# Audio tower: the first up product of the feed-forward moves behind the DFT over the channels, its input turned in the result's PSUM banks

## Chip, cores and metric

One core of a Trainium2 chip. The metric is the device time in microseconds (us) of one execution of the whole program.

## What is computed

Eight sequences of 750 frames by 192 channels pass through three stages; nothing goes from one sequence to another.

```python
# 1. tok: depthwise convolution (7 taps), pointwise product, relu, max over pairs of frames, 2-D DFT, layer norm
h = relu(w_pw @ (depthwise(x, w_dw) + b_dw) + b_pw);  h = max over pairs of frames    # 375 tokens
y = real(fft2(h));  h = layernorm(y) * gamma + beta
# 2. attn (12 heads of 64)
w = layernorm(h) @ w_qkv;  Pi = softmax over tokens(sum of (w / norm over tokens)**2 * temp)
h = h - ((w * Pi) / (1 + sum over tokens(Pi * w * w))) @ w_out + b_out
# 3. ffn with routing
normed = ln(layernorm(h));  scores = sigmoid(normed @ Wr);  routed = the 15% of tokens with the lowest scores
merged = where(routed, attention(normed) @ Wo, (normed + scores * pooled) @ Wm)
g = layernorm(h) + merged;  out = h + g + gelu(ln(g) @ W1) @ W2
```

## The kernel before

The kernel is written by engine, with its instructions in hand-written order and semaphores (`Signal`) between the engines. `pipeline` runs ten steps. A full step works on three sequences at once: the **front** p (stages 1 and 2), the **middle** q = p - 1 (routing, attention and mixing of stage 3) and the **last** r = p - 2 (up and down products of the feed-forward); DVE and ACT also prepare the depthwise convolution of w = p + 1. Step 0 has only a front (`alone`), step 1 a front and a middle (`second`), steps 2 to 7 all three (steps 3 to 6 are a hardware loop), step 8 a middle and a last (`drain`), step 9 a last.

All eight PSUM banks are in use: `xb` (2), `yb` (2) and `zb` (4). `joined(t)` and `frames(t)` name banks: the third tile of the joined values and of the pointwise product share `xb[1]` and `zb[3]` with other work.

PE's order in a full step is: `pointwise(p)`; `forward_up(r, 0)`, the first of six up products, into `yb`; `routed_input(q)` (six transposes of the normed tokens `nr` into `zb`, which wait for `nr_done` and for `n2T_done` of the sequence before); `over_tokens(p)` (DFT over the tokens); `joined_values(q)`; `keys(q, 0)`; `score_sums(q)` (waits for DVE's `scores`); `over_channels(p)` (DFT over the channels; waits for both parts of `zed`); `keys(q, 1)`; `forward_up(r, 1)`; `ranks(q)` (waits for DVE's `less`); `forward_up(r, 2)` and `(r, 3)`; `slots`; `forward_up(r, 4)`; `selected`; `forward_up(r, 5)`; `selected_queries`; `front_input(p)` (transposes of `xh`, waits for all gelus and for DVE); then qkv, attention and down products, `token_out(p)` and, at the end, `forward_input(q)`: the transposes of `n2` into `zb`, which the next step's up products read as `n2T`.

`n2T` has a high part, which ACT copies (L1031), and low parts, which DVE subtracts (L475 and L476 of `stacked_low`). DVE's order round the step's end is: `fifth_norm(q)`, `result(r)`, `third_norm(p)`, `forward_input(q)` (the low parts), `third_norm_end(p)` (waits for POOL's power, L834), then in the next step `pool_pairs`, `block_input`, `routed_input` (low part of `nT`, L588), four of seven depthwise taps less one (six instructions, L392), `scores` (L593 to L596), `block_mix` (L604), `ranks` (L612 to L620), `spectrum_stats`, `slots` (L627) and the norms of the spectrum up to `second_norm` (L469). ACT loads the table of Gelu before the gelus and that of Exp after them (L1084), and then copies `xhT` (L931).

Steps 0, 1 and 8 have products that nobody reads (`idle_products`, L1428, and L1167 ahead of the first `pointwise`).

Of the kernel before, what the change touches and what calls it, by code (L numbers as in the profile page):

```python
# [34 lines left out]
def audio_tower(nc, dram, out):  # L35
# [3 lines left out]
    with ExitStack() as ctx:  # L39
# [247 lines left out]
        def frames(t):  # L287

            return xb[0:P, t] if t < 2 else zb[0:P, 3]

# [68 lines left out]
        def _(dve):  # L359
# [58 lines left out]
            def pool_pairs(b):  # L418
# [3 lines left out]
                for t in range(T):  # L422
                    dve.wait_ge(*relu_done.of(b, t + 1))
                    src = frames(t)
# [173 lines left out]
            def block_mix(b):  # L598

                dve.wait_ge(*z_done.of(b))  # L600
                for k, (t0, t1) in enumerate(((0, 2), (2, 3))):
                    dve.wait_ge(*v_done.of(b, k + 1))
                    src = zb[0:P, 0:2, DV:DV + D] if k == 0 else joined(2)[:, DV:DV + D].unsqueeze(1)
                    dve.tensor_tensor(zed[:, t0:t1, :], src, zed[:, t0:t1, :], ALU.add).then_inc(zm_done.sem, 1)  # L604
# [18 lines left out]
            def slots(b):  # L623
# [3 lines left out]
                dve.tensor_scalar(putT[0:Q, 0:N], zb[0:Q, 2, 0:N], slot[:], None, ALU.is_equal).then_inc(putT_done.sem, 1)  # L627

            def unselected_scores(b):

                dve.wait_ge(*sc_copied.of(b))
                dve.scalar_tensor_tensor(out=putT[Q:Q + 1, 0:N], in0=zb[Q:Q + 1, 2, 0:N], scalar=SEL - 0.5, in1=score_row[Q:Q + 1, 0:N],
# [82 lines left out]
            def forward_input(b):  # L715

                for c in range(CT):
                    dve.wait_ge(*n2T_high.of(b, c + 1))
                    stacked_low(c, n2T, zb[:, c]).then_inc(n2T_done.sem, 1)

            def result(b, i):
# [4 lines left out]
                src = yb[0:P, i, 0:D * (t1 - t0)].rearrange("p (t d) -> p t d", d=D) if not ends(b) else zb[0:P, t0:t1, 0:D]  # L726
# [3 lines left out]
            def step(p, q, r, w):  # L730
# [61 lines left out]
                if front:  # L792
# [3 lines left out]
                    scaled_weights(p)  # L796
                if middle:
# [8 lines left out]
                if ends(p):  # L806
                    third_norm_end(p)
                if middle:
# [3 lines left out]
                if front and not ends(p):  # L812
                    third_norm_end(p)
# [63 lines left out]
        def _(act):  # L877
            def relu(b):
                if not first(b):
                    act.wait_ge(*xhT_ready.before(b))  # L880
                for t in range(T):
                    act.wait_ge(*pw_ready.of(b, t + 1))
                    src = frames(t)
# [80 lines left out]
            def joined_values(b):  # L964
# [7 lines left out]
                for k, (t0, t1) in enumerate(((0, 2), (2, 3))):  # L972
                    src = zb[0:P, 0:2, 0:D] if k == 0 else joined(2)[:, 0:D].unsqueeze(1)
# [50 lines left out]
            def forward_input(b):  # L1024
# [5 lines left out]
                for c in range(CT):  # L1030
                    act.activation(n2T[64 * c:128, c, 0:N], zb[64 * c:128, c, 0:N], ACT.Copy).then_inc(n2T_high.sem, 1)  # L1031
# [7 lines left out]
            def step(p, q, r, w):  # L1039
                front, middle, last = p is not None, q is not None, r is not None  # L1040
                if front:
# [58 lines left out]
                elif front:  # L1100
                    for j in range(IT):
                        squares(p, j)
                    token_exp(p)
                elif middle:
# [16 lines left out]
        def _(pe):  # L1121
# [37 lines left out]
            def pointwise(b, q):  # L1159

                if not first(b):
                    pe.wait_ge(*dw_done.of(b))
                    pe.wait_ge(*h1_done.before(b))
                for t in range(T):
                    if first(b):
                        for _ in range(3 if t == 0 else 4):
# [7 lines left out]
                    bank = frames(t)  # L1174
# [7 lines left out]
            def over_tokens(b):  # L1182
                if first(b):
                    pe.wait_ge(dft_in.sem, DFT)
                pe.wait_ge(*pool_done.of(b))
# [104 lines left out]
            def ranks(b):  # L1290
                pe.wait_ge(*kT_done.of(b))
# [36 lines left out]
            def logits(b, c, r):  # L1328
# [3 lines left out]
                else:  # L1332
                    pe.wait_ge(*prob_done.of(b, 2))
# [53 lines left out]
            def forward_input(b):  # L1387
                pe.wait_ge(*n2_done.of(b))
                stacked_transposes(n2, lambda c: zb[:, c]).then_inc(n2T_ready.sem, 1)
# [14 lines left out]
            def forward_down(b, t, j, q=None):  # L1404
# [6 lines left out]
                o = zb[0:P, t, 0:D] if ends(b) else yb[0:P, t // 2, D * (t % 2):D * (t % 2) + D]  # L1411
# [18 lines left out]
            def step(p, q, r, w):  # L1430
# [5 lines left out]
                if front:  # L1436
                    pointwise(p, q)
                if last and front:
                    forward_up(r, 0)
# [7 lines left out]
                if front:  # L1447
# [5 lines left out]
                if front:  # L1453
                    over_channels(p, q)
# [197 lines left out]
```

## Time and profile before

| | us |
|---|---|
| three runs | 553.09, 553.03, 550.49 (median 553.03) |
| profiled execution, its time | 551.33 |
| its span, first to last instruction | 549.7 |
| PE busy | 498.2 (91%) |
| weight loads busy | 409.3 (74%) |
| DVE busy | 429.7 (78%) |
| ACT busy | 248.6 (45%) |
| POOL busy | 68.5 (12%) |
| mean granted clock of TensorE | 0.982 |

Busy shares are means over ten steps with different limits. A time in brackets behind a timeline row is how long the engine sat idle before it, and what ended the idleness. Ends of matmuls are modelled; the start of the next instruction tells more.

### The profile page before, as it was taken

To read this page: it belongs to the slowest core of one execution; us is meant where nothing else is said; L and a number is where in the kernel's file an instruction comes from. 1 tells how busy PE (TensorE), PEld (TensorE's weight loads), DVE (VectorE), ACT (ScalarE), POOL (GpSimd) and SP (SyncE) were. 2 spreads that over 40 slices of the span, in tenths; PEclk is the share of its full clock that TensorE was granted. 3 is DMA by queue.
4 is the path that set the end of the run, shared out by engine and by line. 5 is a ranking of instruction groups with operands and counts; after the bars stand their busy time and mean duration, and the time that the engine had idled before them with its cause. 6 is when DMAs were issued, how large, how long until landed. Compare 5 with 4: busy or idle time off the path is not lost.

```text
span 549.7 us, 9063 instructions
## 1 busy us (share of the span) xinstructions
PE 498.2 (91%) x3092; PEld 409.3 (74%) x3092; DVE 429.7 (78%) x1260; ACT 248.6 (45%) x631; POOL 68.5 (12%) x67
## 2 busy tenths in 40 slices
PE   3887799889999999999999999999999999979795
PEld 3555478659877888788977987798878887868485
DVE  5778778879988898989988998899888584873340
ACT  3334133542577156724583267515681367315521
POOL 0011011101220013001210122012200130012001
PEclk9799999899999999999999999999999999999889
DMA  8540100010001000000001000100000000000000
GB/s 223 162 136 0 42 2 2 0 43 1 1 2 43 6 17 1 25 20 21 0 0 42 21 0 0 42 17 4 0 0 0 23 0 1 1 22 2 1 14 29
DMA packets 8905, 13.28 MB, mean 24 GB/s; under 512 B 1943, under 2 KB 7442, under 8 KB 8877
## 3 DMA queue, kind: packets, MB, share of 16 engines
q1 hardware_dynamic: 8877, 12.92, 8.4%
q8 instruction: 16, 0.26, 0.2%
q14 instruction: 12, 0.10, 0.1%
HBM read 10.61 MB, written 2.30 MB: 23 GB/s over the span
## 4 chain that ended last, share of the span: by engine, by line
PE 63%; DVE 20%; issue 7%; ACT 6%; POOL 3%; DMA 1%; DVEq 0%; ACTq 0%; SPq 0%; POOLq 0%
PE xb L1248 7%; PE yb L1412 7%; PE xb L1188 5%; PE xb L1200 4%; PE zb L1142 4%; PE zb L1352 3%; POOL rs L834 3%; DVE dw L410 2%; PE zb L1360 2%; DVE dw L392 2%; PE xb L1178 2%; PE xb L1179 2%; PE xb L1239 2%; DVE junk L530 2%; DVE w_sq L522 2%
## 5 line engine op out<-in xcount | busy, mean ns | idle before, releaser
L392 DVE SCALAR_TENSOR_TENSOR dw<-x_in,w_dw_sb,dw 96x750 f32<-96x750 f32 x84 | 78.7, 991 | 1.3 <-ACT dw L893 0.9
L834 POOL TENSOR_TENSOR rs<-ve,half 125x3 f32<-125x3 f32 (+1 forms) x32 | 33.5, 1046 | 366.4 <-DVE ve L380 307.0
L1248 PE MATMUL xb<-scratch,w_sq 128*125 128x192 f32 x288 | 48.8, 327 | 0.8 <-DVE scratch L547 0.6
L1248 PEld LDWEIGHTS xb<-scratch,w_sq 128*125 128x125 f32 x288 | 46.7, 188 | 2.2 <-DVE scratch L547 1.2
L1412 PE MATMUL yb<-w_sb,gelu 128*125 128x192 f32 x252 | 47.4, 332 | 0.0
L1412 PEld LDWEIGHTS yb<-w_sb,gelu 128*125 128x125 f32 x252 | 42.9, 192 | 0.0
L1031 ACT ACTIVATE n2T<-zb 128x375 fp32r<-128x375 f32 (+1 forms) x16 | 7.7, 481 | 62.1 <-PE zb L1134 61.9
L1188 PE MATMUL xb<-dft_n_sb,pooled_h 125*96 125x376 f32 x96 | 34.8, 515 | 1.0 <-DVE pooled_h L425 0.9
L1037 ACT ACTIVATE gelu<-yb,b_sb 128x375 f32<-128x375 f32 x48 | 26.6, 569 | 8.0 <-PE yb L1157 7.2
L1352 PEld LDWEIGHTS zb<-ident_sb,probs 128*125 128x125 f32 x144 | 19.4, 189 | 14.2 <-issue 10.2
L522 DVE TENSOR_TENSOR w_sq<-w_s,xb 128x376 f32<-128x376 f32 x48 | 25.0, 535 | 5.6 <-PE xb L1239 5.6
L1352 PE MATMUL zb<-ident_sb,probs 128*125 128x128 f32 x144 | 24.5, 296 | 5.3 <-ACT probsT L1014 2.8
L1188 PEld LDWEIGHTS xb<-dft_n_sb,pooled_h 125*96 125x96 f32 x96 | 16.0, 174 | 16.2 <-issue 15.2
L940 ACT ACTIVATE w_s<-xb 128x375 f32<-128x375 f32 x48 | 23.9, 499 | 8.8 <-PE xb L1157 8.8
L1200 PE MATMUL xb<-dft_d_sb,scratch 96*125 96x97 f32 x192 | 22.7, 275 | 3.6 <-DVE zed L604 2.0
L952 ACT ACTIVATE scratch<-w_out_sb,natt 128x192 f32<-128x192 f32 x24 | 9.2, 446 | 36.3 <-DVE natt L541 36.3
L1200 PEld LDWEIGHTS xb<-dft_d_sb,scratch 96*125 96x125 f32 x192 | 21.6, 189 | 5.4 <-issue 3.1
L530 DVE CUSTOM_DVE_ANT_0 junk<-w_sq,w_s 128x375 f32<-128x375 f32 x48 | 25.4, 542 | 0.0
L1014 ACT ACTIVATE probsT<-zb 125x384 f32<-125x384 f32 x48 | 22.2, 493 | 6.1 <-PE zb L1352 6.1
L941 ACT ACTIVATE w_sq<-xb 128x375 f32<-128x375 f32 x48 | 24.0, 499 | 0.0
L1149 PE MATMUL xb<-xhT,w_qkv_sb 128*128 128x376 f32 x48 | 19.9, 416 | 4.2 <-ACT w_sq L941 3.5
L368 DVE BATCH_NORM_STATS2 st<-res 125x6 f32<-125x192 f32 x72 | 21.1, 349 | 0.8
(217 smaller groups left out, 1259.3 us busy)
## 6 DMA issues: line engine op xcount, KB each, us to landing
x_in<-in_x SPq DMA_DIRECT2D x7, 567.0 KB, 4.2
out<-res_f SPq DMA_DIRECT2D x7, 281.2 KB
gelu<-in_w_qkv SPq DMA_DIRECT2D x1, 768.0 KB, 6.2
gelu<-in_w SPq DMA_DIRECT2D x1, 768.0 KB, 4.4
w_out_sb<-in_w_out SPq DMA_DIRECT2D x1, 576.0 KB
w_sb<-in_w SPq DMA_DIRECT2D x1, 576.0 KB
rows_sb<-in_rows SPq DMA_DIRECT2D x1, 504.0 KB
dft_n_sb<-in_dft_n SPq DMA_DIRECT2D x1, 493.5 KB
```

The lines of the kernel that those rows point to most:

```text
L392: dve.scalar_tensor_tensor(out=dw[0:C, c, :], in0=x_in[:, c, k:k + S], scalar=w_dw[:, c, k:k + 1], in1=dw[0:C, c, :], op0=ALU.mult, op1=AL ...
L522: dve.tensor_tensor(u[:, j, :], w_s[:, j, :], xb[:, j % 2, 0:NE], ALU.mult).then_inc(u_done.sem, 1)
L530: dve.tensor_tensor_reduce(out=junk[:, j % 2, 0:N], in0=u[:, j, 0:N], in1=w_s[:, j, 0:N], scale=1.0, scalar=0.0, op0=ALU.mult, op1=ALU.add ...
L834: pool.tensor_tensor(out_[:], in_[:], half3[:] if len(in_.shape) == 3 else half3[:, 0, :], ALU.pow).then_inc(rs.sem, 1)
L940: act.activation(w_s[:, j, 0:N], xb[:, j % 2, 0:N], ACT.Copy)
L941: act.activation(w_sq[:, j, 0:N], xb[:, j % 2, 0:N], ACT.Square, accum_out=nrm[:, j:j + 1]).then_inc(sq_done.sem, 1)
L1037: act.activation(gelu[:, j, 0:N], yb[:, j % 2, 0:N], ACT.Gelu, bias=b_1[:, j:j + 1]).then_inc(gelu_done.sem, 1)
L1188: ins = mm(xb[0:C, c, 0:2 * KF], pooled_h[:, t, chan(c)], dft_n[:, t, :], start=(t == 0), stop=(t == T - 1))
L1200: ins = mm(xb[0:P, r, KL * t:KL * t + KL], f[:, c, tok(t)], dft_d[:, r, c, :], start=(c == 0), stop=(c == 1))
L1248: ins = mm(o, u[:, j, tok(t)], w_oa[:, j, :], start=(j == 0), stop=(j == IT - 1))
L1352: ins = pe.transpose(zb[0:P, 2 + j % 2, 128 * t:128 * t + 128], probs[:, j, tok(t)], ident[:])
L1412: ins = mm(o, gelu[:, j, tok(t)], w_2[:, j, :], start=(j == 0), stop=(j == IT - 1))
```

## The change

The first up product of a full step moves on PE from behind `pointwise` to behind `over_channels`, `ranks` and `keys(q, 1)`. For that, `n2` is turned in `yb` in place of `zb`, behind the result of r (`y_done`); DVE takes the low parts in the next step behind `routed_input` and ahead of the taps. `ranks` moves ahead of `keys(q, 1)` and writes `xb[1]`. `over_channels` waits for the third tile's share alone, which ACT and DVE now do first. In step 0 `pointwise(1)`, `relu(1)` and `pool_pairs(1)` take the place of four idle products, so step 1 begins with `over_tokens(1)`. In step 8 the down products go between the turns of the attention, into `xb`, and `ranks` follows `keys(q, 1)`; five idle products precede the last transposes but one. The idle products before the three parts of the first `pointwise` go from 3, 4, 4 to 5, 4, 8.

```diff
+        def frames(b, t):
+            if early(b):
+                return zb[0:P, 1 + t]
             return xb[0:P, t] if t < 2 else zb[0:P, 3]
+        def early(b):
+            return isinstance(b, int) and b == 1
+        def drained(b):
+            return isinstance(b, int) and b == B - 2
...
@@ DVE, block_mix (ACT's joined_values in the same order)
-                for k, (t0, t1) in enumerate(((0, 2), (2, 3))):
+                for k, (t0, t1) in enumerate(((2, 3), (0, 2))):
...
@@ DVE, step
-                if front:
+                if front and not early(p):
                     pool_pairs(p)
...
                     routed_input(q)
+                if last and middle:
+                    forward_input(r)
                 depthwise(w, *taps[0])
...
                     scaled_weights(p)
+                if first(p):
+                    pool_pairs(1)
...
                     third_norm(p)
-                if ends(p):
+                if front:
                     third_norm_end(p)
-                if middle:
+                if middle and not front:
                     forward_input(q)
                 if last and middle and not front:
                     result(r, 1)
-                if front and not ends(p):
-                    third_norm_end(p)
...
@@ PE, pointwise
-                        for _ in range(3 if t == 0 else 4):
+                        for _ in range((5, 4, 8)[t]):
...
@@ PE, over_channels
-                    pe.wait_ge(*v_done.of(q))
-                    pe.wait_ge(*zm_done.of(q))
+                    pe.wait_ge(*v_done.of(q, 1))
+                    pe.wait_ge(*zm_done.of(q, 1))
@@ PE, routed_input
                 pe.wait_ge(*nr_done.of(b))
-                if not first(b):
-                    pe.wait_ge(*n2T_done.before(b))
...
@@ PE, ranks
+                if p is not None:
+                    pe.wait_ge(*sines_done.of(p))
...
-                    ins = mm(zb[0:Q + 1, 2, 0:N], ones_bf[:], less[:, t, 0:N], start=(t == 0), stop=(t == T - 1))
+                    ins = mm(xb[0:Q + 1, 1, 0:N], ones_bf[:], less[:, t, 0:N], start=(t == 0), stop=(t == T - 1))
@@ PE, forward_input
+                if r is not None and not drained(r):
+                    pe.wait_ge(*y_done.of(r))
-                stacked_transposes(n2, lambda c: zb[:, c]).then_inc(n2T_ready.sem, 1)
+                stacked_transposes(n2, lambda c: yb[:, c]).then_inc(n2T_ready.sem, 1)
...
@@ PE, step
-                if front:
+                if early(p):
+                    over_tokens(p)
+                elif front:
                     pointwise(p, q)
-                if last and front:
-                    forward_up(r, 0)
...
                 if drain:
                     forward_up(r, 0)
...
                     over_channels(p, q)
+                if middle and front:
+                    ranks(q, p)
                 if middle:
                     keys(q, 1)
+                if drain:
+                    ranks(q, p)
...
+                if last and front:
+                    forward_up(r, 0)
                 if last:
                     forward_up(r, 1)
...
-                if middle:
-                    ranks(q)
...
                 for j in range(IT):
+                    if drain:
+                        forward_down(r, 0, j)
...
                 if alone:
-                    idle_products(zb[:, 0], 4)
+                    pointwise(1, None)
...
+                if drain:
+                    for j in range(3, IT):
+                        forward_down(r, 1, j)
+                    idle_products(yb[:, 0], 5)
+                if middle:
+                    forward_input(q, r)
```

## Rows read from the trace of the kernel before

**Rows 1.** One full step by windows: busy us (instructions) of each engine, clock, DMA.

```profile
249.62:308.47 58.85, 56.85 (x376) 48.04 (x375) 52.39 (x154) 30.37 (x78) 8.41 (x7) 1.00 0.05 15
```

**Rows 2.** Timeline of DVE round a full step's begin: start, us, instruction, [idle before].

```profile
252.67 0.54 DVE L475 TENSOR_TENSOR n2T<-zb,n2T 128x375 fp32r<-128x375 f32 x1
...
253.83 1.08 DVE L574 SCALAR_TENSOR_TENSOR nr<-nr,rs,rows_sb 125x192 f32<-125x192 f32 x3
...
256.93 0.94 DVE L588 TENSOR_TENSOR nT<-zb,nT 96x750 fp32r<-96x750 f32 x1 [0.24 <-ACT nT L962]
...
263.70 0.56 DVE L604 TENSOR_TENSOR zed<-zb,zed 125x384 f32<-125x384 f32 x1
...
267.01 0.34 DVE L620 SCALAR_TENSOR_TENSOR less<-zb,nr,less 125x125 bf16<-125x125 f32 x1
...
269.92 0.60 DVE L627 TENSOR_SCALAR putT<-zb,slot_sb 64x375 f32<-64x375 f32 x1 [0.65 <-PE zb L1294]
```

**Rows 3.** Timeline of POOL in the same step.

```profile
251.86 1.42 POOL L834 TENSOR_TENSOR rs<-ve,half 125x6 f32<-125x6 f32 x1 [4.19 <-DVE ve L563]
```

**Rows 4.** Timeline of PE in the same step.

```profile
250.29 0.60 PE L1178 MATMUL xb<-w_pw_sb,dw 97*125 97x192 f32 x2
...
254.19 0.47 PE L1149 MATMUL yb<-n2T,w_sb 128*128 128x376 f32 x1
...
255.18 0.81 PE L1127 MATMUL zb<-ident_sb,nr 125*96 125x125 f32 x6
255.88 4.03 PE L1188 MATMUL xb<-dft_n_sb,pooled_h 125*96 125x376 f32 x12
...
263.93 0.49 PE L1287 MATMUL zb<-ident_sb,nr 125*125 125x125 f32 x3
264.66 2.83 PE L1200 MATMUL xb<-dft_d_sb,scratch 96*125 96x97 f32 x24 [0.25 <-DVE zed L604]
267.28 1.26 PE L1142 MATMUL zb<-nT,w_k_sb 96*96 96x376 f32 x6
268.37 0.34 PE L1149 MATMUL yb<-n2T,w_sb 128*128 128x376 f32 x1
...
269.24 0.64 PE L1294 MATMUL zb<-less,ones_bf 125*65 125x375 bf16 x3
...
276.66 0.51 PE L1134 MATMUL xb<-ident_sb,even 125*128 125x125 f32 x3 [0.63 <-DVE even L469]
```

**Rows 5.** Timeline of ACT in the same step: the table load behind the gelus.

```profile
276.02 1.28 ACT L1084 ACT_TABLE_LOAD   x1
```

**Rows 6.** Timeline of DVE in step 0.

```profile
34.50 0.46 DVE L438 TENSOR_TENSOR res<-xb,even 125x291 f32<-125x291 f32 x1 [2.19 <-PE xb L1200]
...
53.70 1.90 DVE L392 SCALAR_TENSOR_TENSOR dw<-x_in,w_dw_sb,dw 96x750 f32<-96x750 f32 x2
```

**Rows 7.** Timeline of PE in steps 0 and 1.

```profile
23.26 6.56 PE L1188 MATMUL xb<-dft_n_sb,pooled_h 125*96 125x376 f32 x12 [0.90 <-DVE pooled_h L425]
...
58.89 0.58 PE L1239 MATMUL xb<-pi_parts,head_sel_sb 128*128 128x376 f32 x2 [1.35 <-DVE pi_parts L515]
...
98.82 0.54 PE L1134 MATMUL xb<-ident_sb,even 125*128 125x125 f32 x3 [1.91 <-DVE even L469]
```

**Rows 8.** Windows with a low clock, columns as in rows 1.

```profile
21.50:28.80 7.30, 6.40 (x14) 2.99 (x13) 4.16 (x5) 3.62 (x4) 0.00 (x0) 0.53 0.99 280
100.40:103.40 3.00, 3.00 (x12) 2.40 (x10) 2.91 (x6) 0.63 (x2) 0.00 (x0) 0.50 0.00 0
516.70:519.60 2.90, 2.90 (x33) 2.46 (x36) 0.38 (x2) 0.67 (x2) 0.00 (x0) 0.50 0.02 6
```

**Rows 9.** Timeline of PE in step 8.

```profile
490.94 0.82 PE L1127 MATMUL zb<-ident_sb,nr 125*96 125x125 f32 x6 [1.86 <-DVE n2T L476]
...
493.61 2.37 PE L1142 MATMUL zb<-w_vm_sb,nT 97*125 97x386 f32 x12 [0.99 <-DVE nT L588]
```

**Rows 10.** Timeline of DVE in step 8.

```profile
529.72 0.56 DVE L727 TENSOR_TENSOR res_f<-yb,res_f 125x384 f32<-125x384 f32 x1 [1.15 <-PE yb L1412]
```

More of the change, by code:

```diff
@@ L725, in result @@
                 dve.wait_ge(*w2_ready.of(b, i + 1))
-                src = yb[0:P, i, 0:D * (t1 - t0)].rearrange("p (t d) -> p t d", d=D) if not ends(b) else zb[0:P, t0:t1, 0:D]
+                src = (xb if drained(b) else yb)[0:P, i, 0:D * (t1 - t0)].rearrange("p (t d) -> p t d", d=D) if not ends(b) else zb[0:P, t0:t1, 0:D]
                 dve.tensor_tensor(y_out[:, t0:t1, :], src,
@@ L971, in joined_values @@
                     act.wait_ge(*ql_ready.before(b))
-                for k, (t0, t1) in enumerate(((0, 2), (2, 3))):
-                    src = zb[0:P, 0:2, 0:D] if k == 0 else joined(2)[:, 0:D].unsqueeze(1)
+                for k, (t0, t1) in enumerate(((2, 3), (0, 2))):
+                    src = zb[0:P, 0:2, 0:D] if k else joined(2)[:, 0:D].unsqueeze(1)
                     act.activation(v[:, t0:t1, :], src, ACT.Copy).then_inc(v_done.sem, 1)
@@ L1030, in forward_input @@
                 for c in range(CT):
-                    act.activation(n2T[64 * c:128, c, 0:N], zb[64 * c:128, c, 0:N], ACT.Copy).then_inc(n2T_high.sem, 1)
+                    act.activation(n2T[64 * c:128, c, 0:N], yb[64 * c:128, c, 0:N], ACT.Copy).then_inc(n2T_high.sem, 1)
             def gelus(b, j):
@@ L1040, in step @@
                 front, middle, last = p is not None, q is not None, r is not None
-                if front:
+                if front and not early(p):
                     relu(p)
@@ L1103, in step @@
                     token_exp(p)
+                    relu(1)
                 elif middle:
@@ L1162, in pointwise @@
                     pe.wait_ge(*dw_done.of(b))
-                    pe.wait_ge(*h1_done.before(b))
+                    if not early(b):
+                        pe.wait_ge(*h1_done.before(b))
                 for t in range(T):
                     if first(b):
-                        for _ in range(3 if t == 0 else 4):
+                        for _ in range((5, 4, 8)[t]):
                             mm(zb[0:C, 0, 0:D], w_pw[:, 0, 0:C], w_pw[:, 0, :], start=True, stop=True)
@@ L1184, in over_tokens @@
                     pe.wait_ge(dft_in.sem, DFT)
+                if early(b):
+                    pe.wait_ge(*h1_done.of(0))
                 pe.wait_ge(*pool_done.of(b))
@@ L1288, in score_sums, with ranks @@
                 ins.then_inc(sb_ready.sem, 1)
[L1290 to L1291 removed]
+            def ranks(b, p):
+                if p is not None:
+                    pe.wait_ge(*sines_done.of(p))
+                else:
+                    pe.wait_ge(*v_done.of(b, 1))
+                    pe.wait_ge(*zm_done.of(b, 1))
                 pe.wait_ge(*less_done.of(b))
                 for t in range(T):
[L1294 removed]
+                    ins = mm(xb[0:Q + 1, 1, 0:N], ones_bf[:], less[:, t, 0:N], start=(t == 0), stop=(t == T - 1))
                 ins.then_inc(rk_ready.sem, 1)
@@ L1410, in forward_down @@
                     pe.wait_ge(*gelu_done.of(b, j + 1))
-                o = zb[0:P, t, 0:D] if ends(b) else yb[0:P, t // 2, D * (t % 2):D * (t % 2) + D]
+                o = zb[0:P, t, 0:D] if ends(b) else (xb if drained(b) else yb)[0:P, t // 2, D * (t % 2):D * (t % 2) + D]
                 ins = mm(o, gelu[:, j, tok(t)], w_2[:, j, :], start=(j == 0), stop=(j == IT - 1))
@@ L1446, in step @@
                     forward_up(r, 0)
-                if front:
+                if front and not early(p):
                     over_tokens(p)
@@ L1542, in step @@
                     attention_out(q)
+                if drain:
+                    forward_down(r, 1, 2)
                 if front:
@@ L1559, in step @@
                     token_out(p)
-                if last and not front:
-                    for t in range(2):
-                        for j in range(IT):
-                            forward_down(r, t, j, q)
+                if drain:
+                    for j in range(3, IT):
+                        forward_down(r, 1, j)
+                    idle_products(yb[:, 0], 5)
                 if middle:
-                    forward_input(q)
+                    forward_input(q, r)
                 if last and not front:
```

21 lines of the change are left out of this document (11 added, 10 removed).

## The prediction, made before the changed kernel ran

> **What bounds the kernel now.** I read the windows first. A full step takes 58.85 us, in which PE is busy for 56.85, DVE for 52.39 and ACT for 30.37, at a granted clock of 1.00 [rows 1]: PE sets the pace with about 2.0 us of idleness, and DVE is close behind. The timeline of PE then shows where PE waits. Between the transposes at a step's begin and `front_input` two waits stand out, 0.25 us for `zed` ahead of `over_channels` and 0.63 us for `second_norm` ahead of `front_input` [rows 4]. The timeline of DVE shows why: it works without a gap from the end of the step before up to `less`, but for 0.24 us, and then waits 0.65 us for PE's `ranks` [rows 2]. So the first 27 us of a step are a race of PE and DVE, and an edit there is worth what it does to both. Last I read the clock: three stretches run at the lower level (1.2 GHz), all in the steps that aren't full [rows 8].
>
> **A full step, worked out in the times of the step shown.** Today the 1.16 us of low parts (252.67 to 253.83) fill the time until POOL's power ends at 251.86 + 1.42 = 253.28 [rows 2, 3]. Without them `third_norm_end` starts at 253.31 instead of 253.83, 0.52 sooner, and DVE idles 0.64 us. What follows on DVE comes 0.52 sooner too, up to the low part of `nT` (256.93), where the 0.24 us wait shrinks to some 0.1: about 0.68 gained. Then the low parts, 1.16 us, have to be paid ahead of the taps. So `scores`, `zed` and `less` come 1.16 - 0.68 = 0.48 us **later**. What covered the low parts, the wait for POOL, is now empty.
>
> PE: `pointwise` ends at 254.19, and the up product of 0.99 us is gone from there [rows 4]. `routed_input` waits for `nr_done` at 253.31 + 1.08 = 254.39; with some 0.14 us for a handover (an estimate: `zed`'s two parts, of which the first takes 0.56 from 263.70, end just ahead of 264.66) it starts at 254.53, and `over_tokens` 0.43 sooner than today, since it now waits for the pooling, which comes 0.52 sooner. `over_tokens`, `joined_values` and `keys(q, 0)` have no other wait and end at 263.93 - 0.43 = 263.50. There `score_sums` waits for DVE's reciprocal, which today ends as `zed` starts, at about 263.69, some 0.2 us ahead of PE; 0.48 later and with the handover that is 264.31. **PE idles 0.81 us.** `over_channels` follows at 264.76: the third tile's share of `zed`, now taken first, is ready at 264.67. So that edit gains what it is meant to, the wait of 0.25 goes, and yet `over_channels` starts 0.10 later than today, with the up product still to do.
>
> It takes 2.62 to the next start (267.28 today) and ends at 267.38. Now `ranks` comes at once, and `less` is done at 267.35 + 0.48 = 267.83, so that PE idles again, until 267.97 (**0.59 us**), with the keys and all up products queued behind it. From there the order is as today plus one up product of 0.87 us (268.37 to 269.24). So `selected_queries` ends 0.10 + 0.59 + 0.87 = 1.56 later. On DVE the wait of 0.65 for `ranks` is gone and `second_norm` comes some 0.35 sooner, but PE is late now: today's 0.63 of slack is on the wrong side. Then ACT: the gelus end 1.55 later, and with them the load of Exp's table at 276.02 [rows 5]. It ends at 278.87 instead of 277.30, while today `xhT`'s copy waits for the transposes until about 277.50 (276.66 and some 0.84); so the copy, and behind it DVE's low parts and the first qkv product, come about 1.4 us later. Behind that nothing in the order changes, and the step is a chain of PE, ACT and DVE in turn, so I take 1.4 us for each full step with taps, steps 2 to 6: **+7.0 us**. Bounds: from below 1.04 (the delay of `front_input` alone: 1.56 and some 0.1 for the last gelu, less 0.63), from above 1.57.
>
> The turning of `n2` into `yb` costs nothing: its added wait for the result of r ends within 0.15 us, and `pointwise`, queued behind it, waits for DVE's `third_norm` until 250.29 anyway. If that cover went, it would cost those 0.15. The relu and ACT's reordered copies go beside PE.
>
> **Step 7** has no taps, so `scores` isn't late there; the wait for `less` and the up product stay. By the same sum `front_input` is 0.1 late and the table load 0.6: **+0.5 us**.
>
> **Step 0.** `over_tokens(0)` takes 6.56 us where a full step's takes 4.03, because it lies in a stretch at a mean clock of 0.53 [rows 4, 7, 8], and ahead of that PE waited for the last taps. Four more idle products fill that wait. The gain is bounded by DVE, which waits 2.19 us for the result and has the taps of the next sequence ahead of it [rows 6]: **-2.2 us**, nothing if the clock still falls. Against it, `pointwise(1)` needs 254.19 - 250.29 = 3.9 us and can't start before the taps end at 53.70 + 1.90 = 55.60, so it ends at about 59.6, where today the products that spread the softmax start at 58.89 [rows 4, 6, 7]: **+0.75 us**. `pool_pairs(1)`, 0.9 us of DVE, lies under `token_out`.
>
> **Step 1.** `over_tokens(1)` takes the place of `pointwise(1)` beside `third_norm`, and the joined values start sooner. `scores` is bound by the taps and hardly moves, but `ranks` no longer comes behind the keys and idle products, so `second_norm`, which PE awaits for 1.91 us [rows 7], gains what DVE waited for `ranks` and more: **-1.5 us** (from 0 to -1.9, that wait). With the wait shorter the clock should stay up behind it, where today 3.00 us run at 0.50 [rows 8]: half of it, **-1.5 us**.
>
> **Step 8.** Its first up product stays between `routed_input` and `joined_values`, and it waits for the low parts, which DVE now takes behind `nT`'s. `routed_input` starts up to 1.16 sooner (its wait of 1.86 was for the low parts [rows 2, 9]), and so `nT`, for which `joined_values` waits until 493.61 today, is ready at about 492.5; the low parts are at 493.65, the up product takes 0.87 and a handover, so `joined_values` starts at 494.7: **+1.1 us**. PE idles some 3.2 us ahead of it (from 490.94 + 0.7 - 1.1 to 493.8), more than ahead of any fall of the clock shown: **+1.5 us**. `ranks` no longer has `forward_up(r, 1)` as cover while it waits for `less`: **+0.9 us**. Later the down products fill gaps of the turns, and the stretch at 0.50 (2.90 us) should stay at full clock: **-1.4 us**. The last transposes but one no longer stand behind 24 down passes: `n2` was ready 1.15 us ahead of the result's release at 529.72 [rows 8 to 10]: **-1.0 us**.
>
> **The sum.** 7.0 + 0.5 - 2.2 + 0.75 - 1.5 - 1.5 + 1.1 + 1.5 + 0.9 - 1.4 - 1.0 = +4.15 us. From the profiled execution's 551.33 that is 555.5; it lies 1.7 below the median of the runs, 553.03, from which it would be 557.2. I say 556.5. Up to 0.5% (2.8 us) counts as no change, which is about what such runs can tell.
>
> **A rule that speaks against the change.** The clock fell where PE had idled, at 21.5, 100.4 and 516.7, and not in a full step, whose waits are short [rows 1, 8]. The Trainium skill, "TensorE: Matmul & The Clock Gate", section "HAM oscillation", says that bursts of products parted by waits can lose the clock on every round. Here that would mean a fall in every full step behind the two new waits; the trace agrees only in steps 0, 1 and 8.
>
> **Rivals.**
> 1. *Faster: DVE isn't late.* If the taps and `scores` come as early as today (POOL's power shorter, or DVE's rows less dense than they look), the waits of 0.81 and 0.59 nearly vanish, PE reaches `front_input` before DVE does, and a full step gains up to 0.35. Then 551.3 - 2.1 - 7.6 + 0.75 + 3.5, about 546. With w as the sum of the two waits `selected_queries` ends 0.87 + w - 0.71 later; today PE has 0.63 to spare there and DVE comes 0.35 sooner, so the gain needs w under 0.15, and from 0.5 on the step gets longer. For it: all steps at the ends that gain. Against: the row of POOL, 1.42 us, and a DVE without gaps.
> 2. *About even.* A full step loses only 0.6, because part of the delay is made up in the attention's waits between PE, ACT and DVE: 3.0 in place of 7.0, about 552. For it: 2.0 us of idleness per step. Against: most of it lies ahead of `front_input`.
> 3. *The clock falls in each full step.* Priced as at 100.4, 1.5 us in six steps: 9 more, about 565. Against: an idle 1.86 and then 0.99 in step 8 today, with 12 passes in 2.37 us behind it at full rate [rows 9].
>
> **Chances.** My forecast 0.48 (own range 553.5 to 560.5), the first rival 0.23, the second 0.23, the third 0.06. The range 548 to 561.5 leaves out half of the first and the third. Faster 0.24; same 0.25, the second rival and a little of the forecast's lower edge; slower 0.51.
>
> **What would show it.** Right: in a full step an idle PE ahead of L1287 (about 0.8) and ahead of L1294 (about 0.6), DVE idle about 0.6 ahead of L574 with POOL as releaser, `front_input` no longer waiting for `second_norm`, a step of about 60.2 us; in step 8 an idle PE of about 3 us ahead of the first up product; step 0's `over_tokens` in about 4 us. Wrong: full steps of 58.9 or less, or a low clock in `over_tokens(0)`.

## The result, and the profile after

The changed kernel takes 556.28 us (median of 17 runs, 554.05 to 558.04) where the kernel before took 552.48 (17 runs, 545.46 to 555.04): a ratio of 1.0107, interval 1.0083 to 1.0132, so about 1.1% slower. The profiled execution has a span of 555.6 us; that of before had 549.7.

I read it by steps, each from the first transpose of `n2` to that of the next step; step 0 is counted up to `third_norm`'s last share, which is DVE's row `res<-xb,res` for the third tile. The difference of 5.9 us lies like this:

| stretch | before, us | after, us | difference | predicted |
|---|---|---|---|---|
| step 0, to `third_norm`'s last share | 72.16 | 72.83 | +0.67 | -1.45 |
| step 1 | 59.88 | 56.52 | -3.36 | -3.0 |
| steps 2 to 6 | 293.97 | 300.25 | +6.28 | +7.0 |
| step 7 | 58.80 | 58.98 | +0.18 | +0.5 |
| step 8, up to the logits | 24.04 | 28.44 | +4.40 | +3.5 |
| step 8, from there to the last transposes but one | 20.60 | 18.24 | -2.36 | -2.4 |
| the end | | | +0.09 | 0 |

First the windows of the full step that answers to [rows 1] and of the two parts of step 8, all after, and then those two parts before (columns as in [rows 1]):

```profile
249.23:309.35 60.12, 57.89 (x374) 47.95 (x375) 52.17 (x154) 30.43 (x78) 8.41 (x7) 1.00 0.05 14
488.58:517.02 28.44, 22.37 (x114) 19.13 (x114) 12.55 (x42) 10.05 (x22) 4.24 (x3) 0.88 0.04 11
517.02:535.26 18.24, 16.91 (x118) 11.71 (x119) 9.46 (x31) 7.50 (x22) 0.96 (x1) 1.00 0.00 1
```

```profile
484.81:508.85 24.04, 19.57 (x116) 16.27 (x113) 12.86 (x43) 9.94 (x22) 4.26 (x3) 1.00 0.05 13
508.85:529.45 20.60, 16.76 (x109) 13.41 (x110) 9.48 (x30) 7.52 (x22) 0.96 (x1) 0.83 0.00 1
```

The full step is 1.27 us longer at a full clock. The first part of step 8 has lost clock (0.88 where it was 1.00), the second has regained it (1.00 where it was 0.83). The timeline of DVE and POOL in that full step, after:

```profile
251.43 1.42 POOL L844 TENSOR_TENSOR rs<-ve,half 125x6 f32<-125x6 f32 x1 [4.19 <-DVE ve L571]
252.88 1.08 DVE L582 SCALAR_TENSOR_TENSOR nr<-nr,rs,rows_sb 125x192 f32<-125x192 f32 x3 [0.56 <-POOL rs L844]
255.80 0.94 DVE L596 TENSOR_TENSOR nT<-zb,nT 96x750 fp32r<-96x750 f32 x1
257.23 0.55 DVE L484 TENSOR_TENSOR n2T<-yb,n2T 64x375 fp32r<-64x375 f32 x1
263.56 0.15 DVE L604 RECIPROCAL put<-sexp 125x3 f32<-125x3 f32 x1
267.04 0.34 DVE L628 SCALAR_TENSOR_TENSOR less<-zb,nr,less 125x125 bf16<-125x125 f32 x1
268.93 0.58 DVE L635 TENSOR_SCALAR putT<-xb,slot_sb 64x375 f32<-64x375 f32 x1
```

DVE now idles 0.56 us for POOL, at the place that the low parts filled [rows 2], and it pays for the low parts between `nT` and the taps. Its wait of 0.65 for `ranks` ahead of `putT` is gone. The comparisons end 17.81 + 0.34 us after the step's start, where they ended 17.56 + 0.34 after it [rows 2]. The timeline of PE shows what that does (the last column is the wait), and that of ACT what follows:

```profile
254.02 0.84 PE L1138 MATMUL zb<-ident_sb,nr 125*96 125x125 f32 x6
263.70 0.59 PE L1299 MATMUL zb<-ident_sb,nr 125*125 125x125 f32 x3 [0.62 <-DVE put L604]
264.25 2.83 PE L1214 MATMUL xb<-dft_d_sb,scratch 96*125 96x97 f32 x24
267.52 0.64 PE L1310 MATMUL xb<-less,ones_bf 125*65 125x375 bf16 x3 [0.44 <-DVE less L628]
269.02 0.34 PE L1160 MATMUL yb<-n2T,w_sb 128*128 128x376 f32 x1
277.19 0.54 PE L1145 MATMUL xb<-ident_sb,even 125*128 125x125 f32 x3
```

```profile
277.16 1.28 ACT L1094 ACT_TABLE_LOAD   x1
278.56 0.46 ACT L941 ACTIVATE xhT<-xb 128x375 fp32r<-128x375 f32 x1
```

Two new waits stand on PE, 0.62 ahead of `score_sums` and 0.44 ahead of `ranks`. The wait of 0.25 ahead of `over_channels` and that of 0.63 ahead of `front_input` [rows 4] are gone; up product 0 follows at 269.02. The table load starts 27.93 us after the step's start, 1.36 later than before [rows 5].

In step 0, the timelines of PE and DVE and a window after, and last PE's row of `over_channels(0)` before:

```profile
23.06 4.00 PE L1202 MATMUL xb<-dft_n_sb,pooled_h 125*96 125x376 f32 x12 [0.91 <-DVE pooled_h L433]
29.11 5.21 PE L1214 MATMUL xb<-dft_d_sb,scratch 96*125 96x97 f32 x24 [2.04 <-ACT scratch L928]
34.46 0.46 DVE L446 TENSOR_TENSOR res<-xb,even 125x291 f32<-125x291 f32 x1 [2.19 <-PE xb L1214]
```

```profile
30.00:32.00 2.00, 2.00 (x11) 2.00 (x11) 2.00 (x3) 0.16 (x1) 0.00 (x0) 0.50 0.71 130
```

```profile
31.50 2.86 PE L1200 MATMUL xb<-dft_d_sb,scratch 96*125 96x97 f32 x24 [1.68 <-ACT scratch L918]
```

`over_tokens(0)` is 2.56 us shorter [rows 7], but the low clock has only moved: it now lies on `over_channels(0)`, which takes 5.21 us where it took 2.86 before, and the wait ahead of it is 2.04 where it was 1.68. DVE waits as long as before [rows 6].

Step 8 after, PE's timeline and windows:

```profile
493.37 0.84 PE L1138 MATMUL zb<-ident_sb,nr 125*96 125x125 f32 x6 [0.73 <-DVE nr L582]
497.10 0.68 PE L1160 MATMUL yb<-n2T,w_sb 128*128 128x376 f32 x1 [2.89 <-DVE n2T L484]
507.35 1.12 PE L1310 MATMUL xb<-less,ones_bf 125*65 125x375 bf16 x3 [1.55 <-DVE less L628]
525.62 1.51 PE L1377 MATMUL zb<-probsT,v 125*32 125x128 f32 x36
```

```profile
498.00:500.00 2.00, 2.00 (x8) 2.00 (x7) 0.00 (x0) 0.00 (x0) 0.00 (x0) 0.50 0.04 8
...
508.00:510.00 2.00, 2.00 (x8) 2.00 (x7) 0.60 (x1) 0.00 (x0) 0.00 (x0) 0.50 0.00 0
```

Two stretches at the lower level follow the two waits. The dip of before at 516.7 [rows 8] is gone: 36 products of `values` take 1.51 us.

### The profile page after: what moved, and what is told of

It is laid out like the page before. It is cut to its first block, busy times and chain, and to the rows that moved or that the text cites. A ratio compares the mean times of both kernels' runs of the same rounds, so it can differ in the third digit from the quotient of the medians.

```text
span 555.6 us, 9094 instructions
## 1 busy us (share of the span) xinstructions
PE 507.4 (91%) x3106; PEld 413.3 (74%) x3106; DVE 427.6 (77%) x1260; ACT 248.7 (45%) x631; POOL 68.5 (12%) x67
## 4 chain that ended last, share of the span: by engine, by line
PE 53%; DVE 20%; issue 17%; ACT 5%; POOL 2%; DMA 1%; DVEq 0%; ACTq 0%; SPq 0%; POOLq 0%
PE xb L1262 6%; PE yb L1431 5%; DVE dw L400 4%; PE zb L1369 3%; DVE dw L418 2%; PE zb L1153 2%; PE zb L1377 2%; PE yb L1160 2%; PE xb L1253 2%; PE xb L1190 2%; POOL rs L844 2%; PE xb L1242 1%; PE xb L1160 1%; ACT w_sq L951 1%; PE yb L1145 1%
## 5 line engine op out<-in xcount | busy, mean ns | idle before, releaser
L1431 PE MATMUL yb<-w_sb,gelu 128*125 128x192 f32 x216 | 40.0, 326 | 0.0
L1431 PEld LDWEIGHTS yb<-w_sb,gelu 128*125 128x125 f32 x216 | 35.7, 187 | 0.0
L1041 ACT ACTIVATE n2T<-yb 128x375 fp32r<-128x375 f32 (+1 forms) x16 | 7.7, 480 | 62.4 <-PE yb L1145 62.2
L1202 PE MATMUL xb<-dft_n_sb,pooled_h 125*96 125x376 f32 x96 | 32.2, 485 | 1.6 <-DVE pooled_h L433 0.9
L1214 PE MATMUL xb<-dft_d_sb,scratch 96*125 96x97 f32 x192 | 25.0, 292 | 2.0 <-ACT scratch L928 2.0
L1214 PEld LDWEIGHTS xb<-dft_d_sb,scratch 96*125 96x125 f32 x192 | 23.8, 205 | 3.3 <-ACT scratch L928 2.7
L1153 PE MATMUL zb<-w_vm_sb,nT 97*125 97x386 f32 (+1 forms) x96 | 22.2, 386 | 2.1 <-DVE nT L596 2.1
```

The costliest lines, as they stand in the source:

```text
L1153: ins = mm(o, a[:, k], b[:, l], start=start and k + l == 0, stop=stop and k == 1)
L1202: ins = mm(xb[0:C, c, 0:2 * KF], pooled_h[:, t, chan(c)], dft_n[:, t, :], start=(t == 0), stop=(t == T - 1))
L1214: ins = mm(xb[0:P, r, KL * t:KL * t + KL], f[:, c, tok(t)], dft_d[:, r, c, :], start=(c == 0), stop=(c == 1))
L1431: ins = mm(o, gelu[:, j, tok(t)], w_2[:, j, :], start=(j == 0), stop=(j == IT - 1))
```

## The experiments

Ratios are against the kernel before, on the same chip. Steps are read from the profile of each. None of the kernels leaves anything out.

**DVE's low parts early again in the full steps.**

```diff
-                if last and middle:
+                if last and middle and not front:
                     forward_input(r)
...
                 if front:
                     third_norm(p)
+                if front and middle and not ends(p):
+                    forward_input(q)
                 if front:
                     third_norm_end(p)
```

> From the changed kernel, VectorE's two low parts of the token to be routed next go back, in the six steps with all stages, to where they stood before (between third_norm and third_norm_end); TensorE's orders, the banks and the last two steps stay as changed. Theory A (the step is longer because VectorE reaches the score row later by these two parts, and TensorE then waits for it): the wait of 0.62 us ahead of score_sums falls below 0.3, the wait ahead of the ranks stays or grows, and a full step takes 59.6 to 59.8 us instead of 60.12, the kernel some 2 us less than the changed one. Rival B (the moved up product costs by itself, having left the place where it covered VectorE's work): the step stays at 60.0 to 60.2. Rival C (the n2 transposes now wait for the banks of the delays): the step stays at 60.1 and a wait stands ahead of the transposes.

Measured: 554.74 us, ratio 1.0108 (1.0042 to 1.0175); a full step takes 59.71. The wait ahead of `score_sums` is gone, that ahead of `ranks` is 0.46, and one of 0.47 has come ahead of `routed_input`. Theory A holds for 0.41 us of the 1.27 in a full step; most of the loss must come from elsewhere. The 2 us expected for the whole kernel don't show in the ratio, which is that of the change (1.0107). Rival C falls: no wait stands ahead of the transposes.

**The orders of before, with the banks and ends of the change.**

```diff
@@ DVE, step: low parts as in before, but third_norm_end first at the ends
@@ PE, step
                 elif front:
                     pointwise(p, q)
+                if last and front:
+                    forward_up(r, 0)
...
-                if middle and front:
+                if second:
                     ranks(q, p)
                 if middle:
                     keys(q, 1)
-                if drain:
-                    ranks(q, p)
...
-                if last and front:
-                    forward_up(r, 0)
                 if last:
                     forward_up(r, 1)
...
+                if last:
+                    ranks(q, p)
```

> From the changed kernel: in steps 2 to 7 TensorE's and VectorE's orders up to the routing front are those of before (up product 0 behind the pointwise product, ranks behind up product 1, low parts at the step's end, also in the last step but one and in the last), while step 1's order, the banks, the early fifth and sixth down products and the drained results stay as changed. Theory A (order alone makes the loss): a full step takes 58.6 to 58.9 us as before, step 1 keeps its gain of 3.4, the last step loses its wait of 2.9 us ahead of up product 0 with the fall of the clock behind it, and the span is 543 to 546 us, below both kernels. Rival B (the banks or the reversed order of the second norm make the loss): a full step stays above 59.5 and the kernel at 550 us or more. Rival C (the low parts' new bank makes the transposes wait): 59.0 to 59.5 and a wait ahead of the n2 transposes.

Measured: 542.46 us, ratio 0.9881 (0.9819 to 0.9943), span 539.1; a full step takes 58.36 to 58.39, and step 8 up to the transposes 41.28 where before took 44.64 and the change 46.68. Theory A, and more of it than expected (a span of 543 to 546): the order makes the loss, while the banks, the third tile's share taken first and the ends, all still in, together gain. Against before this profile is shorter by 3.35 us in step 1, 3.36 in step 8 and 2.30 in steps 2 to 6. Its full step by windows, and from its timeline `score_sums`, `over_channels` and the one wait that PE has ahead of the queries' copy:

```profile
244.26:302.62 58.36, 56.62 (x374) 47.94 (x375) 52.31 (x154) 30.20 (x78) 8.40 (x7) 1.00 0.06 15
```

```profile
258.54 0.49 PE L1299 MATMUL zb<-ident_sb,nr 125*125 125x125 f32 x3
258.87 2.78 PE L1214 MATMUL xb<-dft_d_sb,scratch 96*125 96x97 f32 x24
270.78 0.51 PE L1145 MATMUL xb<-ident_sb,even 125*128 125x125 f32 x3 [0.60 <-DVE even L477]
```

**`ranks` alone, and up product 0 alone.** From the kernel above, one part of the order at a time:

```diff
@@ ranks alone
-                if second:
+                if middle and front:
                     ranks(q, p)
                 if middle:
                     keys(q, 1)
...
-                if last:
+                if drain:
                     ranks(q, p)
@@ up product 0 alone
-                if last and front:
-                    forward_up(r, 0)
                 if drain:
...
+                if last and front:
+                    forward_up(r, 0)
                 if last:
                     forward_up(r, 1)
```

> The kernel e2_orders_of_before with one part of the change in its full steps: ranks ahead of the second keys, where it lost the keys and up product 1 as cover. Theory A (ranks waits there for VectorE's comparisons, and the gelus, the table load and the queries' copy are late by it): a wait of 0.5 to 0.7 us ahead of ranks, and a full step of 58.6 to 59.0 us instead of 58.38, the kernel 1.5 to 3.5 us slower than e2. Rival B (the 0.60 us that TensorE waits for second_norm ahead of front_input in e2 takes it up): the wait ahead of ranks is there, the one ahead of front_input is gone, and the step stays at 58.3 to 58.5.

> The kernel e2_orders_of_before with the other part of the change in its full steps: up product 0 behind over_channels and the second keys, the low parts still early. Theory A (behind the pointwise product it filled a wait for VectorE's normalised tokens; that wait is now empty, and the 0.87 us are paid later): TensorE waits 0.4 to 0.8 us ahead of routed_input, over_channels starts at most 0.2 earlier in the step, and a full step takes 58.9 to 59.2 us instead of 58.38. Rival B (TensorE runs ahead through the whole front by the 0.99 us that it no longer spends there, and the order is worth nothing): no wait ahead of routed_input, 58.3 to 58.5.

Measured: `ranks` alone 547.53 us, ratio 0.9960 (0.9924 to 0.9996), up product 0 alone 547.67, ratio 0.9946 (0.9905 to 0.9987). A full step takes 59.21 and 59.25, both just above the expected ranges. Each costs some 0.87 us by itself. The rows of PE, first of `ranks` alone, then of the up product alone:

```profile
265.54 0.64 PE L1310 MATMUL xb<-less,ones_bf 125*65 125x375 bf16 x3 [0.48 <-DVE less L628]
268.32 0.44 PE L1160 MATMUL yb<-n2T,w_sb 128*128 128x376 f32 x1 [0.26 <-ACT gelu L1047]
274.72 0.54 PE L1145 MATMUL xb<-ident_sb,even 125*128 125x125 f32 x3
```

```profile
253.67 0.85 PE L1138 MATMUL zb<-ident_sb,nr 125*96 125x125 f32 x6 [0.47 <-DVE nr L582]
262.98 2.78 PE L1214 MATMUL xb<-dft_d_sb,scratch 96*125 96x97 f32 x24
```

Of `ranks`, Theory A is right and slightly small (0.85 over 58.36 against at most 0.6): PE waits 0.48 ahead of `ranks` and then 0.26 for a gelu ahead of up product 2, where `ranks` stood in the kernel above; and the 0.60 that PE had to spare ahead of `front_input` didn't save it. Of the up product, Theory A: `over_channels` starts 262.98 - 248.37 = 14.61 us into the step, exactly where it starts with the up product behind `pointwise` (258.87 - 244.26 = 14.61). At its old place the up product cost nothing.

**Up product 0 ahead of `score_sums`.**

```diff
                     keys(q, 0)
+                if last and front:
+                    forward_up(r, 0)
+                if middle:
                     score_sums(q)
...
-                if last and front:
-                    forward_up(r, 0)
                 if last:
                     forward_up(r, 1)
```

> From the changed kernel, up product 0 alone moves, from behind the second keys to ahead of score_sums, where TensorE waits 0.62 us for VectorE; everything else stays. Theory A (the loss is a wait for VectorE and not work): the up product of 0.86 us fills the wait, the row ahead of score_sums is 0 to 0.2 us idle, over_channels starts 0.2 to 0.3 later, and a full step takes 59.3 to 59.9 us, depending on how much of it comes back as a wait ahead of the ranks and behind. Rival B (VectorE is the bound of the whole step, and the order on TensorE does not matter): 60.0 to 60.2, the wait now elsewhere. Rival C (over_channels 0.25 later makes the step longer): 60.3 or more.

Measured: 556.2 us, ratio 1.0125 (1.0063 to 1.0187); a full step takes 59.64, 0.48 less than the change. The wait of 0.62 is filled; 0.45 stays ahead of `ranks`, and one of 0.26 for a gelu comes behind. Theory A, at the middle of its range; only `over_channels` isn't 0.2 to 0.3 later but starts 15.02 us into the step, as in the change. The span, 553.8, shows 1.8 us of it, since steps 0 and 1 took 0.5 us longer in this execution; the median over the executions doesn't show it.

**The low parts behind the comparisons.**

```diff
@@ DVE, step
-                if last and middle:
+                if last and middle and not front:
                     forward_input(r)
...
                     ranks(q)
+                if last and middle and front:
+                    forward_input(r)
```

> From the changed kernel, VectorE's two low parts in the full steps move from ahead of the taps to behind the comparison for the ranks, that is behind the row that TensorE waits for twice. Up product 0 needs them and stands behind the second keys. Theory A (the score row and the comparisons are late by the low parts): both waits of TensorE ahead of score_sums (0.62) and ranks (0.44) fall below 0.2, and a full step takes 59.1 to 59.5 us. Rival B (VectorE is full over the step, so that its work only changes place): 60.0 to 60.2. Rival D (up product 0 now waits for its low parts): a wait of 0.3 to 1 us ahead of up product 0, and the step at 59.6 to 60.2.

Measured: 551.96 us, ratio 1.0018 (0.9983 to 1.0053); a full step takes 59.14. The wait ahead of `score_sums` is gone, that ahead of `ranks` stays at 0.46: Theory A by the step, but not in its second wait, which belongs to the place of `ranks` and not to the low parts. No wait for the low parts shows.

**Step 8's low parts ahead of `nT`.**

```diff
@@ DVE, step
-                if last and middle:
+                if last and middle and front:
                     forward_input(r)
...
                 if front:
                     third_norm_end(p)
+                if ends(p):
+                    forward_input(q)
```

> From the changed kernel, only the low parts that the last step but one hands to the last (step 8) go back to the end of step 7, ahead of nT; the full steps stay as changed, at 60.1 us. Theory A (the 2.89 us that TensorE waits ahead of up product 0 in step 8, and the fall of the clock behind it, come from the two low parts standing behind nT's): the wait falls below 0.5, no stretch at 0.50 stands between that up product and the joined values, and step 8 takes 44 to 45 us up to its n2 transposes instead of 46.7; the kernel gains about 2. Rival B (routed_input then waits for the low parts as before and nT comes 1.1 later): 46 to 46.7. Rival C (the clock falls in any case, since the wait ahead of the ranks stays): the wait goes, but a stretch at 0.50 is still there, and the gain is under 1.

Measured: 553.23 us, ratio 1.0050 (1.0014 to 1.0087); step 8 takes 43.51 us in place of 46.68, 3.2 less. Theory A, and better than its range, for the first wait: it is 0.19, and no fall follows. But the second dip of Rival C stays, behind the wait for the comparisons, though the gain is more than the 1 us that went with it. From the timeline of PE and the windows of this kernel (the clock is the third figure from the right, 0.60):

```profile
495.33 0.44 PE L1162 MATMUL yb<-n2T,w_sb 128*128 128x376 f32 x1 [0.19 <-DVE n2T L484]
505.18 1.12 PE L1312 MATMUL xb<-less,ones_bf 125*65 125x375 bf16 x3 [1.49 <-DVE less L628]
```

```profile
505.00:509.00 4.00, 3.82 (x15) 3.59 (x16) 0.63 (x2) 1.05 (x2) 0.00 (x0) 0.60 0.00 0
```

With `ranks` behind up product 1 too, in the kernel with the orders of before, the same wait is 0.63, the clock stays up, and step 8 takes another 2.2 us less (41.28):

```profile
493.28 0.64 PE L1310 MATMUL xb<-less,ones_bf 125*65 125x375 bf16 x3 [0.63 <-DVE less L628]
```

```profile
493.00:497.00 4.00, 3.72 (x23) 3.34 (x24) 1.28 (x3) 1.92 (x5) 0.00 (x0) 1.00 0.00 2
```

**Idle products in step 0, and in step 1.** From the change; the same on the orders of before; and that with three more in step 1:

```diff
@@ PE, step, the first two kernels
+                if alone:
+                    idle_products(zb[:, 0], 3)
                 if front:
                     over_channels(p, q)
@@ PE, step, the third also
+                    if second:
+                        idle_products(yb[:, 0], 3)
                     joined_values(q, p)
```

> From the changed kernel, three idle products stand between over_tokens(0) and over_channels(0), where TensorE waits 2.04 us for ScalarE's copies; everything else stays. Theory A (over_channels(0) takes 5.21 us instead of 2.83 because the clock falls behind this wait, and that ate the gain of the filled wait ahead of over_tokens(0)): over_channels(0) takes about 2.85 us at a granted clock of 1.00, VectorE's first share of the modulus comes at 32.0 to 32.6 instead of 34.5, and step 0 is about 2 us shorter, and the kernel as much. Rival B (the clock falls all the same, since these products are too few): 5.2 us, no gain. Rival C (step 0 is bound by something else, the taps of the next sequence on VectorE or the loads): over_channels(0) is short, but step 0 gains under 0.7.

> The kernel e2_orders_of_before with the three idle products of e5_step0_idle_products in step 0. If the gain of e5 is Theory A's, step 0 is 1 to 2 us shorter than in e2 (where over_channels(0) took 3.53 us, partly at the lower clock) and the span 537 to 538.5 against 539.1; if it is Rival B's or C's, 538.5 to 539.5.

> The kernel e7_orders_and_step0 with three more idle products, in step 1 ahead of the joined values, where TensorE waits 2.05 us for VectorE's nT and the clock then falls for some 3 us. Theory A (VectorE's taps, 5.55 us behind nT, set when the scores go on, so that the slow joined values cost nothing): the stretch at 0.50 is gone, and the time from the last share of the result in step 0's end to the n2 transposes of step 2 stays at 56.4 to 56.6 us; the kernel stays at 540 to 542 us. Rival B (the dip costs part of its 3 us): that time falls to 55.0 to 56.0 us. Rival C (the products stand in the way of the joined values): 56.8 or more.

Measured: 555.24 us, ratio 1.0106 (1.0029 to 1.0182); 540.97, ratio 0.9851 (0.9778 to 0.9924); 541.55, ratio 0.9862 (0.9832 to 0.9892). The first one's rows in step 0:

```profile
29.35 2.86 PE L1214 MATMUL xb<-dft_d_sb,scratch 96*125 96x97 f32 x24 [0.18 <-ACT scratch L928]
```

```profile
32.43 0.45 DVE L446 TENSOR_TENSOR res<-xb,even 125x291 f32<-125x291 f32 x1
```

Theory A in the first one's profile: DVE's share comes 2.0 us sooner and `third_norm`'s last share at 70.80 instead of 72.83. But its ratio is that of the change, with an interval of 0.8% (4 us) to either side, so the time over the executions neither shows nor excludes the 2 us. And the second kernel missed the expected 537 to 538.5: its span, 539.4, isn't below the 539.1 without these products, in whose profile the clock fell late and `over_channels(0)` took 3.53. In its own profile `over_channels(0)` takes 2.86 and DVE's share comes 0.28 us sooner than without these products (32.53 for 32.81), but from there to `third_norm`'s last share it is 38.81 us in place of 38.38: the clock falls further on, behind a wait of 1.23 ahead of `front_input` and another of 0.66:

```profile
40.52 0.51 PE L1145 MATMUL xb<-ident_sb,even 125*128 125x125 f32 x3 [1.23 <-DVE even L477]
42.01 0.41 PE L1160 MATMUL xb<-xhT,w_qkv_sb 128*128 128x376 f32 x1 [0.66 <-ACT xhT L941]
```

```profile
42.00:46.00 4.00, 3.99 (x13) 3.46 (x14) 3.94 (x6) 1.63 (x5) 0.00 (x0) 0.57 0.00 0
```

The third kernel's clock falls there too (38.82 us). The first has the same two waits, 1.23 and 0.66, but its clock stays at 1.00 (38.37 us). `third_norm`'s last share comes at 70.80, 71.34 and 71.57 in the three. That the fall alone makes the 0.4 us isn't shown: the profile of the low parts behind the comparisons has 38.77 us without one there. In step 1 Theory A holds: the clock stays at 1.00, and the step takes 56.44 us against 56.55. So a fall of some 3 us there costs 0.1 us at most; the taps hold `score_sums` back anyway.

## Why the prediction was right

The mechanism in the full steps held, and the time forecast, 556.5, lies 0.2 us from the median. That closeness is in part luck. The two profiled executions differ by 5.9 us where my terms add up to 4.15: step 0 and the first part of step 8 came out 2.1 and 0.9 us longer than I had said, steps 1 to 7 together 1.4 shorter. The medians differ by only 3.8 us, and 556.5 was a choice between two sums, 555.5 and 557.2.

**The full step.** The waits were predicted as 0.81 and 0.59 and measured as 0.62 and 0.44, DVE's idle time for POOL as 0.64 and measured as 0.56, the step as 60.2 and measured as 60.12. DVE's comparisons were to end 0.48 later; counted from DVE's `third_norm` (`nr<-res,ag,rows_sb`) they end 0.46 later (15.78 + 0.34 us behind it, where they ended 15.32 + 0.34). The prediction said that the table load would hand the delay on to the queries' copy and from there to the end of the step. The runs show this more sharply than it was put. Start of that copy (ACT's first `xhT`) and the rest, both after the step's start, with the waits on PE:

| full step of | `routed_input` waits | `score_sums` | `ranks` | `front_input` | copy starts at | step | step - copy |
|---|---|---|---|---|---|---|---|
| before | 0 | 0 | 0 | 0.63 | 28.16 | 58.85 | 30.69 |
| the change | 0 | 0.62 | 0.44 | 0 | 29.33 | 60.12 | 30.79 |
| low parts early | 0.47 | 0 | 0.46 | 0 | 28.92 | 59.71 | 30.79 |
| up product 0 ahead of the scores | 0 | 0 | 0.45 | 0 | 28.85 | 59.64 | 30.79 |
| low parts behind the comparisons | 0 | 0 | 0.46 | 0 | 28.35 | 59.14 | 30.79 |
| `ranks` alone | 0 | 0 | 0.48 | 0 | 28.42 | 59.21 | 30.79 |
| up product 0 alone | 0.47 | 0 | 0 | 0.66 | 28.36 | 59.25 | 30.89 |
| the orders of before | 0 | 0 | 0 | 0.60 | 27.47 | 58.36 | 30.89 |

From the copy on every full step takes 30.7 to 30.9 us, whatever stood ahead. So a step is as long as its way to that copy, and the three edits of order set it: `ranks` 0.85, up product 0 0.89, both together 59.71 - 58.36 = 1.35, which is less than their sum (with both moved no wait for a gelu stands behind `ranks`), and the late low parts 0.41 on top. Against that the rest of the change gains 0.49 (58.85 to 58.36), and 1.35 + 0.41 - 0.49 = 1.27. I had 1.4 for the net of the same parts. The 0.1 to 0.2 by which the last column is longer than in before appear in every kernel with the new banks, but they are no cost: it is the mark that has moved. DVE's `third_norm` starts 2.24 us behind the transposes before, and 2.03 behind them in all the others. The rows, before and with the orders of before:

```profile
251.69 1.07 DVE L567 SCALAR_TENSOR_TENSOR nr<-res,ag,rows_sb 125x192 f32<-125x192 f32 x3
```

```profile
246.29 1.07 DVE L575 SCALAR_TENSOR_TENSOR nr<-res,ag,rows_sb 125x192 f32<-125x192 f32 x3
```

From the copy to the next `third_norm` it is 32.93 us before, 32.92 with the orders of before and with up product 0 alone, and 32.82 in the other five. So turning `n2` in `yb` costs nothing, as predicted, and the 0.49 of gain lies ahead of the copy. Counted from `third_norm`, `score_sums` starts at 12.24 before [rows 4] and at 12.25 with the orders of before, `over_channels` at 12.97 and at 12.58: 0.39 of the gain stands right where the third tile's share is now taken first. No run changes that edit alone.

**Step 0 is the term that failed.** I took 2.2 us for `over_tokens(0)` at full clock, "nothing if the clock still falls". It took 4.00 us as said, but PE then waited 2.04 us for ACT's copies (1.68 before), which I hadn't looked at, and the clock fell there instead. The price of `pointwise(1)` came as said: from DVE's first share (the row of [rows 6]) to `third_norm`'s last it is 37.66 us before and 38.37 after, 0.71 more, where 0.75 was predicted. With the wait for the copies filled, the last share of `third_norm` comes 72.16 - 70.80 = 1.36 us sooner than before in the one profile in which the clock stays up through step 0, where 1.45 was predicted; in the two others, whose clock falls at some 42 us, 0.82 and 0.59 sooner. What lacked was the next wait behind the one that is filled.

**Steps 1 and 8.** In step 1 -3.36 for -3.0; in step 8 the second part as said (-2.36 for -2.4), the first 0.9 more: the second dip, behind the 1.55 us ahead of `ranks`, hadn't been priced beside the first. The experiments split step 8: the low parts 3.2 us, the place of `ranks` another 2.2.

**The rivals.** The first wanted the two waits under 0.15 together; they are 1.06. The second wanted 0.6 for a full step; it is 1.27. (What I held against it was read wrongly: of some 2.0 us of idleness only 0.25 + 0.63 lie ahead of `front_input`.) The third wanted a fall of the clock in each full step: it stays at 1.00. The Trainium skill, "TensorE: Matmul & The Clock Gate", section "HAM oscillation", warns of bursts parted by waits. The traces agree in step 8, where the clock fell behind waits of 2.89, 1.55 and 1.49 us, but not in the full steps, where waits of 0.4 to 0.6 us brought no fall. Nor does the length alone part them: the first part of step 8 before has a wait of 1.86 us and one of 0.99 [rows 9] and stays at 1.00.

Putting the order back and keeping the rest is the version to take: 1.2 to 1.5% faster than before by three kernels, two of them with idle products added; the intervals reach from 0.6 to 2.2%.

## What to carry to other kernels

Look for one instruction from which the rest of a step takes the same time whatever happened ahead, and measure an edit at that instruction; here it is ACT's copy behind a table load, 30.8 us from the end. Work placed where an engine waits anyway can be free, and moving it away can cost its full duration later (here 0.89 us for 0.87), though the waiting time looks like a gain. Where a wait with a low clock behind it is filled, look at the next wait on the same engine before counting the gain, and at the one behind that: in step 0 the fall moved twice.

## What the runs showed that I had not expected

Whether the clock falls behind a wait of some 2 us in step 0 isn't set by the length of that wait alone. `over_channels(0)` took 2.86 us behind a wait of 2.29, 3.53 behind 1.91, 3.62 behind 2.27, 4.45 behind 2.28, 5.18 behind 2.17, 5.21 behind 2.04, 5.00 behind 2.70 and 5.09 behind 2.82, in kernels that differ only in later steps. With the wait filled it took 2.86 in all three, but in two of them, as in the one with 2.86 behind 2.29, the clock fell some 10 us later instead. These up to 2.35 us come and go between executions, so one execution says little about an edit in step 0. In step 1 a fall of the clock for some 3 us cost next to nothing, but in the execution with up product 0 alone the windows from 80 to 86 us were all at 0.50, and there the step took 58.10 in place of 56.5:

```profile
80.00:86.00 6.00, 6.00 (x21) 5.88 (x20) 4.95 (x8) 2.15 (x9) 0.00 (x0) 0.50 0.00 0
```
